# First attention layer: products with the values in one group every second step

## The chip, the cores and the metric

The kernel runs on the 8 cores of one Trainium2 chip (two dies, cores 0 to 3 and 4 to 7). Every core runs the same program on its own share of the work, and nothing is exchanged between them. The metric is the time of the slowest core in microseconds (us).

Engine names are those of the profile: PE is TensorE (PEld its weight loads), DVE VectorE, ACT ScalarE, POOL GpSimd, SP the sync engine that issues nearly all DMAs. PE writes its results to PSUM; DVE and ACT read them there. Each engine runs its own instructions strictly in the order in which they are written.

## What is computed

Two transformer layers. Each adds the results of an attention and of a feed-forward branch to its input. The first layer, cut to what matters here:

```python
xn = _layernorm(x)
latent = xn @ w_kv_down
k, v = split(latent @ w_kv_up)         # 16 heads of 64
q = xn @ w_q
att = softmax(causal(q @ k.T * 64 ** -0.5))
y = att @ v                            # the products with the values
x = x + y @ w_out + ffn_fp4(xn)        # tokens 1024, width 128
```

`ffn_fp4` rounds its operands to a 4-bit grid in blocks of 16. The second layer has 16 heads of width 8 with a relative bias and a feed-forward branch with ternary weights.

## The kernel before

**Tiling of the first layer.** A core holds 8 tiles of 128 tokens. The 16 heads are worked on in 8 pairs (`it` = 0 to 7), and a pair has 8 query tiles, so there are 64 units `k = 8 * it + pos`. `ORDER = [0, 7, 1, 6, 2, 5, 3, 4]` gives the query tile `i` at each position: even positions hold the small tiles 0 to 3, odd positions the large ones 7 to 4. A causal query tile `i` meets `i + 1` key tiles, so a unit's score is up to 1024 columns wide for each of its two heads.

**Life of a unit.** PE computes its scores (`scores`, L598 and the causal mask L600), DVE takes the negated maxima (L924 for a large tile, L926 for both heads of a small one), ACT the exponentials (L767), PE turns the probabilities in tiles of 128 (`turned`, L614), ACT (L779) and, for head 0 of large tiles, DVE (L936) copy them out of PSUM into `probT`. Then `product` (L631) multiplies them with the values: for each key tile two matmuls, one a head, with weights of 64 columns, each into its own half of the partitions of `ybank`. All other matmuls of this stage but these have 128 columns of weights. After four units of a pair DVE scales the four results at once (`normalise`, L952, writes `y_sb`), and PE multiplies them with `w_out` (task "out", L683); DVE adds that to `x_tok` (L963).

**Side work.** Keys and queries of the next pair are projected one 512-column half at a time (tasks "K", "Q", L574). They and the "out" tasks share a single PSUM place, the ring "side": each claims it when the one before has been read. For a "K" or "Q" half the reading takes ACT (`high`, L753, two instructions) and then DVE (`low`, L914 or L912, two instructions). The ring "half" has two places of 512 columns for the turned probabilities, the values ("V", L571), the row sums ("r", L675) and the feed-forward tiles (L690, L695, L700). The ring "wide" has two places of 1024 columns for scores.

**What sets the order.** A step `k` is written out by hand in a loop of each engine. On PE, step `k` does the scores of unit `k + 2` (head 0, or both heads of a small tile), turns the first part of unit `k`, does the products of unit `k - 1` (`BEHIND = 1`), the scores of head 1 of a large unit `k + 2`, the tasks of `half_at(k)`, the second part of the turning of a large unit `k`, and the task of `side_at(k)`. On DVE, step `k` takes the maxima of unit `k + 2`, copies, finishes the side task of step `k - 1` (`from_side`), then the second maxima, the feed-forward steps and `normalise`. The side tasks of a pair are K, K, Q, Q at positions 0 to 3, the "out" of the second half of the pair before at 4, the "out" of this pair's first half at 6. In the text P(n) is the product of unit n, and a pair of products means the two matmuls of one key tile.

`probT` has two buffers for small and two for large tiles; a copy into one waits for the product of unit `k - 4` (`pv_done`).

**After the first layer.** SP loads the bias bands of the second layer as soon as `y_free` reaches 14 (the second `normalise` of pair 6). When all engines are through with the first layer, the second begins with a long chain of DMA issues on SP (L1225 to L1239).

Of the kernel before, what the change touches and what calls it, by code (L numbers as in the profile page):

```python
# [25 lines left out]
def two_layers(nc, x, w_kv_down, w_kv_up, w_q, w_out, w_gate, w_up, w_down,  # L26
# [5 lines left out]
    PAIRS = HD // P  # L32
# [5 lines left out]
    with ExitStack() as ctx:  # L38
# [80 lines left out]
        with L0:  # L119
# [106 lines left out]

            ORDER = [0, 7, 1, 6, 2, 5, 3, 4]
            UNITS = PAIRS * TPB
            AHEAD, BEHIND = 2, 1
            STEPS0 = UNITS + 3  # L230
            assert sorted(ORDER) == list(range(TPB)) and TILES == TPB == PAIRS

            def unit(k):

                it, pos = k // TPB, k % TPB
                return it, pos, ORDER[pos], ORDER[pos] >= QT

            def score_tasks(k):
                return [("S", k, 0), ("S", k, 1)] if unit(k)[3] else [("S", k)]

            def turn_tasks(k, part):

                w = (unit(k)[2] + 1) * P
                o, e = part * BANK, min((part + 1) * BANK, w)
                if e <= o:
                    return []
                heads = [(0, 1)] if 2 * (e - o) <= BANK else [(0,), (1,)]
                return [(("T", k, part, n), a, o, e) for n, a in enumerate(heads)]
# [6 lines left out]
            def ffn_at(k):  # L255

                return [(j, k - FFN0 - FFN_EVERY * j) for j in range(TILES) if 0 <= k - FFN0 - FFN_EVERY * j <= FFN_EVERY]
            assert FFN0 + FFN_EVERY * TILES < STEPS0

# [13 lines left out]
            def side_at(k):  # L273

                it, pos = k // TPB, k % TPB
                found = []
                if pos < 4 and it + 1 < PAIRS:
                    found.append(("KKQQ"[pos], it + 1, pos % 2))
                if pos == (4 if it < PAIRS else 1) and it:
                    found.append(("out", it - 1, 1))  # L280
                if pos == 6 and k < UNITS:
                    found.append(("out", it, 0))
                return found

# [2 lines left out]
            for k in range(AHEAD):  # L287
                order["wide"] += score_tasks(k)
            for k in range(STEPS0):
                if k + AHEAD < UNITS:  # L290
# [24 lines left out]
            def freed(eng, task):  # L315
                ring, turn, s = place_of[task]
                eng.wait_ge(free[ring][s], turn + 1)
# [16 lines left out]
            def probT_at(k):  # L334
                return probT_of[unit(k)[3]][k // 2 % 2]
# [212 lines left out]
            def _(pe):  # L548
# [68 lines left out]
                def product(k, part):  # L617
                    it, pos, i, big = unit(k)
                    if part == 0:
                        if pos % QT == 0 and k:  # L620

                            pe.wait_ge(y_free, k // QT)
                        if pos == 0:
                            for h in range(2):
                                freed(pe, ("V", it, h))
                    for task, heads, o, e in turn_tasks(k, part):
                        freed(pe, task)
                    q = slice(pos % QT * P, (pos % QT + 1) * P)
                    for kt in range(part * QT, min((part + 1) * QT, i + 1)):
                        for a in range(2):  # L630
                            last = nc.tensor.matmul(ybank[a * HS:(a + 1) * HS, q], v_sb[it % 2][:, kt, a * HS:(a + 1) * HS], probT_at(k)[:, a, kt * P:(kt + 1) * P],  # L631
                                                    start=(kt == 0), stop=(kt == i), skip_group_check=True)
                    if part == int(big):
                        last.then_inc(pv_done, 1)
# [75 lines left out]
                def all_scores(k):  # L710
                    for heads in ([(0,), (1,)] if unit(k)[3] else [(0, 1)]):
                        scores(k, heads)
                for k in range(AHEAD):
                    all_scores(k)
                for k in range(STEPS0):

                    later = k + AHEAD if k + AHEAD < UNITS else None
                    if later:
                        scores(later, (0,) if unit(later)[3] else (0, 1))
                    if k < UNITS:  # L720
                        turned(k, 0)
                    if 0 <= k - BEHIND < UNITS:
                        product(k - BEHIND, 0)
                    if later and unit(later)[3]:
                        scores(later, (1,))
                    if 0 <= k - BEHIND < UNITS and unit(k - BEHIND)[3]:
                        product(k - BEHIND, 1)
                    others(half_at(k))
                    if k < UNITS and unit(k)[3]:
                        turned(k, 1)  # L730
                    others(side_at(k))

            @block1.scalar
            def _(act):
# [129 lines left out]
                def all_exponentials(k):  # L864
                    for heads in ([(0,), (1,)] if unit(k)[3] else [(0, 1)]):
                        exponentials(k, heads)
                for k in range(AHEAD):
                    all_exponentials(k)
                for k in range(STEPS0):
                    later = k + AHEAD if k + AHEAD < UNITS else None  # L870
# [13 lines left out]
            def _(dve):  # L884
# [156 lines left out]
                scale_of(0)  # L1041
                for k in range(STEPS0):
                    it, pos = k // TPB, k % TPB
                    later = k + AHEAD if k + AHEAD < UNITS else None
                    if later:
                        maxima(later, (0,) if unit(later)[3] else (0, 1))
                    if k < UNITS:
                        copy_turned(k, 0)

                    from_side(side_at(k - 1) if k else [])  # L1050
                    if later and unit(later)[3]:
                        maxima(later, (1,))
                    for task in half_at(k):
                        if task[0] == "tile down":

                            freed(dve, [earlier for m in range(k) for earlier in side_at(m)][-1])
                            side_work(task)
                            freed(dve, task)
                    if k < UNITS:
                        copy_turned(k, 1)  # L1060
                    if pos in (2, 6) and k < UNITS:
                        invert(it, pos // QT)
                    for j, d in ffn_at(k):
                        feed_forward(j, d)
                    if k in QUANT_AT:
                        stage, q = QUANT_AT[k]
                        (scale_of if stage == "scale" else spacing_of)(q)
                    tables(k)
                    if pos == 4 and k < UNITS:
                        normalise(it, 0)  # L1070
                    if pos == 0 and it:
                        normalise(it - 1, 1)


# [522 lines left out]
```

## Time and profile before

| | |
|---|---|
| Time, median of 3 runs | 617.36 us (616.23 to 618.76) |
| Span of the profiled execution, slowest core (7) | 617.7 us; other cores 611.4 to 617.2 |
| First layer's steps in it | about 38 to 372 us |
| Second layer's DMA chain, then its attention | 374 to 470 us, 470 to 617 us |
| Busy share of the span | PE 79%, DVE 55%, ACT 50%, POOL 15% |
| Busy of the profile's groups in this stage | L598 110.2 us, L614 84.5, L631 77.6 (576 pairs of products) |

The profile tells for each engine what it did when, and what ended each idle time. In the first layer's steps PE is busy nearly throughout; its idle times there add up to under 20 us. Times in rows are from the start of the span. A timeline row is: start, duration, engine, line, operation, output<-input, shape, count, and in brackets the idle time before it with what ended it. Matmuls are pipelined, so that the durations of neighbouring rows overlap: how long something takes on PE is the difference of two starts.

### The profile page before, as it was taken

How to read it: one execution, taken by the hardware profiler on the slowest of the kernel's cores; microseconds unless marked ns; L12 is line 12 of the kernel's file. 1: busy time of each engine (PE TensorE's matmuls, PEld its weight loads, DVE VectorE, ACT ScalarE, POOL GpSimd, SP SyncE). 2: the span in 40 equal slices, each digit the busy share in tenths (PEclk: the TensorE clock that was granted, in tenths of full speed). 3: DMA queues.
4: the chain of work that ended last, by engine and by line, in shares of the span. 5: the costliest groups of instructions: out<-in, count | busy, mean ns of one | idle time of the engine just before them, and what ended most of it. 6: DMA issues, size and time to landing. Idle time of an engine off the chain costs nothing. (4 is left out here: it accounts for less than half of the span.)

```text
span 617.7 us, 9203 instructions; the slowest of 8 cores (611.4 to 617.7 us)
## 1 busy us (share of the span) xinstructions
PE 488.7 (79%) x3629; PEld 328.7 (53%) x3629; DVE 341.0 (55%) x522; ACT 308.4 (50%) x617; POOL 93.6 (15%) x100
## 2 busy tenths in 40 slices
PE   2799889999989999999999994300005999999996
PEld 1457766867767778778778772200002543535342
DVE  3469568577486686767686735100004884847500
ACT  1567567666566676675766642300000045464664
POOL 1015343016044110303011116000000000000000
PEclk9869899999989999999999996855555699999999
DMA  8502004002011020020110772030149400000000
GB/s 215 122 12 70 1 7 97 11 2 70 0 25 46 1 69 2 1 70 1 42 28 3 153 166 34 24 62 25 37 142 142 61 1 2 1 1 2 2 1 17
DMA packets 26820, 27.30 MB, mean 44 GB/s; under 512 B 11050, under 2 KB 21202, under 8 KB 26650
## 3 DMA queue, kind: packets, MB, share of 16 engines
q1 hardware_dynamic: 26682, 26.62, 19.8%
q8 instruction: 29, 0.48, 0.3%
q10 hardware_dynamic: 96, 0.10, 0.1%
q14 instruction: 13, 0.11, 0.1%
HBM read 15.52 MB, written 2.76 MB: 30 GB/s over the span
## 5 line engine op out<-in xcount | busy, mean ns | idle before, releaser
L1450 ACT ACTIVATE pT<-slot 128x1024 f32<-128x1024 f32 x64 | 63.9, 1026 | 148.8 <-PE slot L1352 140.9
L1499 DVE TENSOR_REDUCE nm_half<-slot 128x2 f32<-128x1024 f32 x64 | 75.1, 1221 | 106.9 <-PE slot L1332 103.0
L598 PE MATMUL slot<-k_st,q_st 128*128 128x512 f32 (+3 forms) x384 | 110.2, 407 | 4.7 <-DMA k_st<-k_st 4.1
L767 ACT ACTIVATE prob<-slot,negmax 128x1024 f32<-128x1024 f32 (+7 forms) x128 | 94.2, 742 | 19.1 <-DVE negmax L926 12.8
L1327 PE MATMUL slot<-ks_all,qs_all 64*128 64x512 f32 x128 | 35.4, 560 | 79.5 <-DMA qs_all<-q_rows 78.7
L924 DVE TENSOR_REDUCE negmax<-slot 128x1 f32<-128x1024 f32 (+3 forms) x64 | 65.4, 1022 | 50.1 <-PE slot L600 49.5
L614 PE MATMUL slot<-ident,prob 128*128 128x128 f32 x576 | 84.5, 282 | 8.5 <-ACT xqT L803 3.2
L779 ACT ACTIVATE probT<-slot 128x512 f32<-128x512 f32 (+2 forms) x112 | 59.1, 544 | 61.9 <-PE slot L614 61.5
L598 PEld LDWEIGHTS slot<-k_st,q_st 128*128 128x128 f32 x384 | 65.3, 198 | 28.5 <-issue 19.7
L631 PE MATMUL yspace<-probT,v_sb 128*64 128x128 f32 x1152 | 77.6, 280 | 2.4 <-DVE y_sb L952 2.4
L614 PEld LDWEIGHTS slot<-ident,prob 128*128 128x128 f32 x576 | 64.3, 145 | 15.5 <-ACT r_sb L818 5.0
L631 PEld LDWEIGHTS yspace<-probT,v_sb 128*64 128x64 f32 x1152 | 62.1, 137 | 13.4 <-issue 10.3
L1327 PEld LDWEIGHTS slot<-ks_all,qs_all 64*128 64x128 f32 x128 | 13.5, 208 | 99.0 <-DMA qs_all<-q_rows 79.5
L926 DVE TENSOR_REDUCE negmax<-slot 128x2 f32<-128x256 f32 (+3 forms) x32 | 25.9, 810 | 26.4 <-PE slot L600 26.2
L936 DVE COPY probT<-slot 128x512 f32<-128x512 f32 (+1 forms) x48 | 31.7, 660 | 6.1 <-PE slot L614 5.9
L1363 PE MATMUL yspace<-pT,v_all 128*32 128x512 f32 x256 | 34.1, 604 | 0.8 <-ACT pT L1450 0.8
L533 POOL TENSOR_TENSOR he<-hu,gu 128x352 f32<-128x352 f32 x8 | 7.5, 935 | 164.7 <-DVE hu L977 164.7
L1346 PE MATMUL slot<-qs_all,ks_all 64*128 64x512 f32 x128 | 29.9, 479 | 2.9 <-DVE nm_half L1499 2.6
L600 PE MATMUL slot<-causal,identb 128*128 128x128 bf16 x128 | 30.3, 237 | 0.0
L1352 PE MATMUL slot<-band,flip 128*128 128x240 f32 (+2 forms) x160 | 27.6, 295 | 0.0
L1352 PEld LDWEIGHTS slot<-band,flip 128*128 128x128 f32 x160 | 20.9, 189 | 10.9 <-issue 10.9
L767 ACT ACTIVATION_READ_ACCUMULATOR prob<-slot,negmax 128x1 f32 x128 | 26.3, 206 | 0.0
(211 smaller groups left out, 613.8 us busy)
## 6 DMA issues: line engine op xcount, KB each, us to landing
k_st<-k_st SPq DMA_DIRECT2D x32, 256.0 KB, 4.0
band<-x_vals SPq DMA_DIRECT2D x1, 2048.0 KB, 18.5
band<-x_vals SPq DMA_DIRECT2D x1, 1792.0 KB, 23.0
ks_all<-k_rows SPq DMA_DIRECT2D x4, 384.0 KB, 11.5
ks_all<-zero_row SPq DMA_DIRECT2D x2, 736.0 KB
wkv_all<-in_L_attn_w_kv_up_dram SPq DMA_DIRECT2D x1, 1024.0 KB, 10.7
k_rows<-k_out SPq DMA_DIRECT2D x2, 512.0 KB, 13.8
qs_all<-zero_row SPq DMA_DIRECT2D x2, 384.0 KB
```

Source lines behind the costliest of these rows:

```text
L598: nc.tensor.matmul(ps[:, base + o:base + o + m], q_st[it % 2][a][:, i * P:(i + 1) * P], k_st[it % 2][a][r][:, o:o + m], start=(r == 0), st ...
L614: last = nc.tensor.transpose(ps[:, x0:x0 + P], prob_at(k)[:, a, c:c + P], ident[:, :])
L631: last = nc.tensor.matmul(ybank[a * HS:(a + 1) * HS, q], v_sb[it % 2][:, kt, a * HS:(a + 1) * HS], probT_at(k)[:, a, kt * P:(kt + 1) * P], ...
L767: op = nc.scalar.activation(prob_at(k)[:, a, 0:w], at_slot(task)[:, base:base + w], ACT.Exp, bias=negmax[:, pos, a:a + 1], accum_out=sums[ ...
L779: frees(nc.scalar.activation(probT_at(k)[:, heads[0]:heads[-1] + 1, o:e], src, ACT.Copy), task)
L924: nc.vector.tensor_reduce(negmax[:, pos, a:a + 1], at_slot(task)[:, 0:w], AX.X, ALU.max, negate=True).then_inc(neg_ready, 1)
L936: frees(nc.vector.tensor_copy(probT_at(k)[:, heads[0], o:e], at_slot(task)[:, 0:e - o]), task)
L1327: last = nc.tensor.matmul(ps[:, a * BANK:(a + 1) * BANK], qs_all[own, z, p, i * P:(i + 1) * P], ks_all[own, z, p, h * BANK:(h + 1) * BANK] ...
L1352: last = nc.tensor.matmul(ps[:, a * BANK + o:a * BANK + o + w], turning[:, :], band[:, 4 * z + 2 * hp + a, k, x:x + w], start=False, stop= ...
L1363: last = nc.tensor.matmul(ymain[32 * j:32 * j + 32, :], v_all[:, kt, 4 * z + j, :], pT[j // 2][kt % PT_DEEP][:, j % 2, :], start=(kt == 0) ...
L1450: freeing(nc.scalar.activation(pT[hp][kt % PT_DEEP][:, :, :], ring(("x", z, n))[:, :].rearrange("p (j t) -> p j t", t=BANK), ACT.Exp), ("x ...
L1499: freeing(nc.vector.tensor_reduce(nm_half[:, h, :, p * QT + i], ring(("m", z, u))[:, :].rearrange("p (a t) -> p a t", t=BANK), AX.X, ALU.m ...
```

## The change

The products are no longer done in every step. In every odd step `k`, at the place of the first product part, PE now does the product of the small unit `k - 3` and both parts of the product of the large unit `k - 2`. An even step has none. Everything that hangs on the products moves by one position: `normalise` from 4 to 5 and from 0 to 1 of the next pair, the "out" of a pair's first half from 6 to 7, the last "out" by one step, and there is one more step at the end.

```diff
-            AHEAD, BEHIND = 2, 1
-            STEPS0 = UNITS + 3
+            AHEAD = 2
+            STEPS0 = UNITS + 4
...
-                if pos == (4 if it < PAIRS else 1) and it:
+                if pos == (4 if it < PAIRS else 2) and it:
                     found.append(("out", it - 1, 1))
-                if pos == 6 and k < UNITS:
+                if pos == 7 and k < UNITS:
                     found.append(("out", it, 0))
...
                     if k < UNITS:
                         turned(k, 0)
-                    if 0 <= k - BEHIND < UNITS:
-                        product(k - BEHIND, 0)
+                    if k % 2 and 0 <= k - 3 < UNITS:
+
+                        product(k - 3, 0)
+                        product(k - 2, 0)
+                        product(k - 2, 1)
                     if later and unit(later)[3]:
                         scores(later, (1,))
-                    if 0 <= k - BEHIND < UNITS and unit(k - BEHIND)[3]:
-                        product(k - BEHIND, 1)
                     others(half_at(k))
...
-                    if pos == 4 and k < UNITS:
+                    if pos == 5 and k < UNITS:
                         normalise(it, 0)
-                    if pos == 0 and it:
+                    if pos == 1 and it:
                         normalise(it - 1, 1)
```

PE at position 2, the step between the two tasks on which the side ring turns: before, from the projection of the second key half (`latT,wkv_all`) over the scores of a small unit and its turning to the projection of the first query half (`xnT,wq_all`).

```order
L574 MATMUL yspace<-latT,wkv_all 128x512
L598 MATMUL slot<-k_st,q_st 128x384 x2
L600 MATMUL slot<-causal,identb 128x128
L598 MATMUL slot<-k_st,q_st 128x384 x2
L600 MATMUL slot<-causal,identb 128x128
L614 MATMUL slot<-ident,prob 128x128 x4
L631 MATMUL yspace<-probT,v_sb 64x128 x16
L574 MATMUL yspace<-xnT,wq_all 128x512
```

Now:

```order
L574 MATMUL yspace<-latT,wkv_all 128x512
L598 MATMUL slot<-k_st,q_st 128x384 x2
L600 MATMUL slot<-causal,identb 128x128
L598 MATMUL slot<-k_st,q_st 128x384 x2
L600 MATMUL slot<-causal,identb 128x128
L614 MATMUL slot<-ident,prob 128x128 x4
L574 MATMUL yspace<-xnT,wq_all 128x512
```

The 16 matmuls of the large unit have gone from between the two side tasks; they stand in the next, odd step, in one group with 2 of the small unit before it.

PE at the end of position 7 and at position 0 of the next pair, before: the row sums, the rest of the turning, the scores of the next small unit, its turning, a product and the first key half.

```order
L675 MATMUL slot<-ident,rwide 128x128 x4
L614 MATMUL slot<-ident,prob 128x128 x2
L598 MATMUL slot<-k_st,q_st 128x256 x2
L600 MATMUL slot<-causal,identb 128x128
L598 MATMUL slot<-k_st,q_st 128x256 x2
L600 MATMUL slot<-causal,identb 128x128
L614 MATMUL slot<-ident,prob 128x128 x2
L631 MATMUL yspace<-probT,v_sb 64x128 x10
L574 MATMUL yspace<-latT,wkv_all 128x512
```

Now:

```order
L675 MATMUL slot<-ident,rwide 128x128 x4
L614 MATMUL slot<-ident,prob 128x128 x2
L683 MATMUL yspace<-wo_all,y_sb 128x128 x4
L598 MATMUL slot<-k_st,q_st 128x256 x2
L600 MATMUL slot<-causal,identb 128x128
L598 MATMUL slot<-k_st,q_st 128x256 x2
L600 MATMUL slot<-causal,identb 128x128
L614 MATMUL slot<-ident,prob 128x128 x2
L574 MATMUL yspace<-latT,wkv_all 128x512
```

The "out" task (L683) has come in one step ahead of the key projection that claims its place, and the product between has gone.

DVE at the same place (positions 7 and 0), before: second maxima, two feed-forward instructions, the maxima of the small unit, `normalise`, and the work of position 1.

```order
L963 TENSOR_TENSOR x_tok<-yspace,x_tok 128x256 x2
L924 TENSOR_REDUCE negmax<-slot 128x1
L360 TENSOR_SCALAR he<-hu 128x352
L362 TENSOR_SCALAR he<-he 128x352
L926 TENSOR_REDUCE negmax<-slot 128x2
L952 TENSOR_TENSOR y_sb<-yspace,r_sb 128x512
```

Now (the lines of DVE's code are one higher in the changed kernel):

```order
L925 TENSOR_REDUCE negmax<-slot 128x1
L360 TENSOR_SCALAR he<-hu 128x352
L362 TENSOR_SCALAR he<-he 128x352
L927 TENSOR_REDUCE negmax<-slot 128x2
L964 TENSOR_TENSOR x_tok<-yspace,x_tok 128x256 x2
L925 TENSOR_REDUCE negmax<-slot 128x1
```

The addition of "out" now stands behind the maxima of the small unit.

## Rows read from the trace of the kernel before

**Rows 1.** Cores: span of the slowest, mean granted clock of TensorE.

```profile
core 7: 617.7 us, clock 0.897
```

**Rows 2.** Stretches: from:to, length, busy time (count) by engine, clock, DMA.

```profile
core 7: us, PE busy (x) PEld busy (x) DVE busy (x) ACT busy (x) POOL busy (x), PEclk, DMA share, GB/s
...
100.00:370.00 270.00, 261.01 (x2266) 203.30 (x2265) 185.02 (x288) 175.24 (x409) 55.88 (x56) 0.99 0.19 44
```

**Rows 3.** Waits of PE, 38 to 372 us: us in total, times, longest.

```profile
PE slot L614 <- ACT xqT L803: 3.2, 1, 3.2
...
PE yspace L631 <- DVE y_sb L952: 2.4, 2, 2.1
PE yspace L574 <- DVE k_st L914: 2.2, 4, 0.8
PE slot L669 <- POOL wd_raw L372: 1.9, 1, 1.9
```

**Rows 4.** Timeline of PE around one product group, pair 3, position 7.

```profile
208.01 1.17 PE L598 MATMUL slot<-k_st,q_st 128*128 128x512 f32 x4
...
209.09 1.04 PE L614 MATMUL slot<-ident,prob 128*128 128x128 f32 x8
210.06 1.09 PE L631 MATMUL yspace<-probT,v_sb 128*64 128x128 f32 x16
211.09 1.20 PE L598 MATMUL slot<-k_st,q_st 128*128 128x512 f32 x4
...
212.20 0.60 PE L675 MATMUL slot<-ident,rwide 128*128 128x128 f32 x4
212.64 0.38 PE L614 MATMUL slot<-ident,prob 128*128 128x128 f32 x2
212.78 0.48 PE L598 MATMUL slot<-k_st,q_st 128*128 128x256 f32 x2
```

**Rows 5.** Timeline of PE, position 2 of pair 5.

```profile
262.60 0.61 PE L614 MATMUL slot<-ident,prob 128*128 128x128 f32 x4
263.14 1.97 PE L631 MATMUL yspace<-probT,v_sb 128*64 128x128 f32 x32
...
265.50 1.12 PE L574 MATMUL yspace<-xnT,wq_all 128*128 128x512 f32 x2
```

**Rows 6.** Timeline of DVE at the same place.

```profile
262.80 0.96 DVE L926 TENSOR_REDUCE negmax<-slot 128x2 f32<-128x768 f32 x1 [0.40 <-PE slot L600]
264.05 1.39 DVE L914 TENSOR_TENSOR k_st<-yspace,k_st 64x512 fp32r<-64x512 f32 x2 [0.29 <-ACT k_st L753]
```

**Rows 7.** Timeline of PE, position 4 of pair 2.

```profile
148.88 1.75 PE L631 MATMUL yspace<-probT,v_sb 128*64 128x128 f32 x28
...
151.56 1.06 PE L683 MATMUL yspace<-wo_all,y_sb 128*128 128x128 f32 x8
```

**Rows 8.** Timeline of DVE at the same place.

```profile
148.33 1.23 DVE L926 TENSOR_REDUCE negmax<-slot 128x2 f32<-128x1024 f32 x1 [1.73 <-PE slot L600]
149.59 1.39 DVE L912 SCALAR_TENSOR_TENSOR q_st<-yspace,q_st 64x512 fp32r<-64x512 f32 x2
```

**Rows 9.** Timeline of PE, position 0 of pair 5.

```profile
254.07 0.41 PE L614 MATMUL slot<-ident,prob 128*128 128x128 f32 x2
...
255.65 1.13 PE L574 MATMUL yspace<-latT,wkv_all 128*128 128x512 f32 x2
```

**Rows 10.** Timeline of DVE, from position 5 of pair 4 to position 0 of pair 5.

```profile
244.46 2.35 DVE L977 RECIPROCAL hu<-eg 128x352 f32<-128x352 f32 x1
...
251.79 0.75 DVE L963 TENSOR_TENSOR x_tok<-yspace,x_tok 128x256 f32<-128x256 f32 x2
...
254.59 0.68 DVE L926 TENSOR_REDUCE negmax<-slot 128x2 f32<-128x512 f32 x1
```

**Rows 11.** Stretches of core 7 and of core 5 behind a wait of 2.1 us.

```profile
176.00:180.00 4.00, 3.90 (x18) 3.20 (x19) 3.96 (x7) 1.26 (x3) 0.37 (x1) 0.62 0.00 0
...
176.00:180.00 4.00, 3.66 (x20) 2.38 (x21) 3.96 (x7) 1.70 (x3) 0.33 (x1) 1.00 0.00 0
```

## The prediction, made before the changed kernel had run

> **What bounds the kernel now.** I read the views in this order. The cores first: the slowest one, core 7, has a span of 617.7 us [rows 1], 0.3 us above the median of the three timed runs (617.36 us), so I add the sum to 617.7 and take 0.3 off at the end. Then the stretches: between 100 and 370 us, nearly all of the changed stage, PE is busy for 261 of 270 us, DVE for 185 and ACT for 175 [rows 2]. PE sets the pace there, and what it is spared counts in full as long as nothing else becomes late. Then the waits of PE in this stage [rows 3]: one of 3.2 us behind a copy of ACT, one of 1.9 us for POOL (both in the first nine steps), 2.4 us in two waits for `y_sb`, and four waits, 2.2 us together, of the side task L574 for DVE's L914. The last row matters most: a chain over ACT and DVE already arrives at PE's side tasks with nothing to spare.
>
> **What the change saves on PE.** The number of products stays at 576 pairs; that of groups falls from 64 to 32. What a group costs beside its products is read from one of 8 pairs [rows 4]. Eight transposes start at 209.09 and the group at 210.06, 0.97 us later. Where scores follow transposes directly, two of them take 0.14 (212.64 to 212.78); with six more at 0.11 that makes 0.80 for eight. Entering costs 0.17. The group lasts 1.03 until the scores start; two groups of 8 and 16 pairs last 1.09 and 1.97 [rows 4, 5], so a pair is 0.11 and 8 pairs are 0.87: leaving costs 0.16. The scores behind it take 1.11 to the next transposes, and 1.08 without a group ahead (208.01 to 209.09): 0.03. In all about 0.35 us a group, at most 32 * 0.35 = 11.2 us.
>
> Not all of it can be had. The first nine steps hold two long waits [rows 3] that come from DVE and POOL chains. Up to there the savings go into the waits, and new waits too. But the products of units 6 and 7, done before the second wait until now, then stand behind it: 18 pairs, +2.0. Step 3 also gets P(0) and P(1), 18 pairs and 2.3 us, where it had P(2), 4 pairs and 0.8: DVE's chain to the first wait begins behind that step's turning, so I put the start 1.5 us later (between 0 and 3). Behind the second wait 56 groups become 29: -27 * 0.35 = -9.5. In the last steps, which have no scores, the last two products and `normalise` follow one another openly: +0.5.
>
> The waits for `y_sb` go (-2.4): `normalise` and the first product that overwrites its input are now two steps apart on PE, not one.
>
> **What the change uncovers.** This decides it. Every even step loses its product of 5 to 8 pairs, 0.9 to 2.1 us with its group cost, and in an even step PE stands ahead of a side task that must wait for the reader of the one before. On DVE that reader stands behind the maxima of the small unit whose scores PE has just written, so it can't be early, however much time DVE had before.
>
> Position 2, first query half behind second key half. The scores are complete at about 262.7; DVE takes the maxima (0.96), is held for ACT's copy by 0.29, and its two subtractions (1.39) end at 265.44 [rows 6]. PE starts L574 at 265.50 [rows 5]: no slack at all, with 16 pairs (16 * 0.11 + 0.35 = 2.1 us) between. Without these PE is there 2.1 us earlier and waits. Since the longer group of the odd step lets DVE catch up ahead of this chain, 0.2 us may come off; `normalise` (0.7) moves into the same stretch of DVE, where it just fits. I take 1.9 us for each of five pairs (1 to 5; pair 0 lies ahead of the first long wait, and pair 6 has feed-forward tiles between): +9.5. Bounds 1.0 (if the chain comes 1 us sooner) and 2.1.
>
> Position 4, "out" behind second query half. Maxima 1.23 and subtractions 1.39 of DVE, end 150.98 [rows 8]; PE starts L683 at 151.56 [rows 7], so 0.6 slack against 14 pairs, 1.9 us. That leaves 1.3; in other pairs the slack is between 0.1 and 1.3 by the same reading. 1.2 us for five pairs (one has feed-forward tiles there): +6.0. Bounds 0.5 and 1.8.
>
> Position 0, first key half behind "out" of the first half. Here the side task itself has moved one step nearer to its follower. Behind the small scores DVE now has the maxima (0.68) and then both additions of "out" (0.75 together) [rows 10], 1.5 us with the starts; PE has only the transposes, 0.34 [rows 9], and some 0.1 more. Wait about 1.2 to 1.3, where there was none, in pairs 1 to 6; in pair 1 it is hidden by the wait for POOL. In pair 3 a reciprocal of 2.35 us [rows 10] stands on DVE ahead of these maxima (step 23): it caused the 2.1 us wait for `y_sb` of today and makes this one 2.9. 4 * 1.3 + 2.9 = +8.1. Bounds 0.8 and 2.0 for each of the four.
>
> Position 6 has no side task any more. PE reaches the next large scores earlier; the exponentials that free their place end 0.2 us too late by the same comparison: 6 * 0.2 = +1.2, from 0 to 0.5 each.
>
> No other order changes what is late. SP's bias bands are asked for a step later, some 5 us nearer to the end of the stage; they were there early, and I take 0, at most +2. POOL's order stays.
>
> **The clock.** Behind the 2.1 us wait for `y_sb` core 7 had a mean clock of 0.62 over 4 us, which is a part at 1.2 GHz, the lower of its two levels; core 5 kept 2.4 GHz after the same wait [rows 11]. The new waits of 2 us and more (about six) will be followed by such falls now and then. On core 7 the fall cost about 0.5 to 1 us against core 5. Three more of them at 1 us: +3.0, between 0 and 12.
>
> **Sum.** -9.5 + 2.0 + 1.5 + 0.5 - 2.4 + 9.5 + 6.0 + 8.1 + 1.2 + 3.0 = +19.9 us. 617.7 + 19.9 - 0.3 = 637.3; I say 637.
>
> **The rivals.** (1) The groups are what counts, and the waits stay small: DVE and ACT have idle time, so the chains come sooner when PE calls for them. For it: the two are busy only two thirds of the stage [rows 2]. Against it: the chain starts with scores that PE itself writes in the same even step, so their idle time can't be used for it. Price: all terms of uncovered waits and of the clock are 0, 617.7 - 9.5 + 2.0 - 2.4 - 0.3 = 607.5; with all 32 groups and nothing lost at the start, 604. The Trainium skill, "TensorEngine Tiling (Array Packing)", Key Properties, has it that a change of the tiling mode drains the engine, while a change between tiles of one mode doesn't; by this rule alone, half as many changes make the kernel faster. Rows 4, with 0.35 us a group, agree with it.
>
> (2) Half covered: the chains come about 1 us sooner everywhere. Then position 2 costs 5 * 1.0, position 4 5 * 0.5, position 0 4 * 0.8 + 1.5, the clock 0, the start 0: 617.4 - 9.4 + 12.2 = 620, or 614 to 628 around it.
>
> (3) The clock falls behind most of the new waits, and the slower PE work makes the chains longer in turn: up to 12 us for it and the upper bounds of the waits (+9): 617.4 + 19.9 + 9 + 9 = 655. The Trainium skill, "TensorE: Matmul & The Clock Gate", HAM oscillation, describes kernels whose idle times between bursts of matmuls bring the clock down again and again. Rows 11 show one core of two doing so; no row shows it repeated.
>
> **How the numbers follow.** My forecast (628 to 648): 0.64. Rival 1 (603 to 611): 0.09. Rival 2 (614 to 628): 0.15. Rival 3 (648 to 662): 0.12. The likeliest is 637. The range 618 to 652 leaves out rival 1, the lower third of rival 2 and the upper part of rival 3, together about 0.2. A measurement can tell about 0.5% (3 us) from no change: faster than 614.3 has 0.10, within 0.5% 0.06, slower 0.84.
>
> **What would show it.** PE: L631 in 32 groups, none in an even step, with the scores 0.35 us a group sooner over two groups. The waits of PE: L574 <- DVE L915 (L914 now) at position 2, about ten us over five or six times; L683 <- DVE L913 at position 4, about 6 us; L574 <- DVE L964 at position 0, about 8 us; L631 <- `y_sb` gone. The stage should end 17 to 22 us later (now at about 372), and the second layer should be as long as before. It is wrong if these waits are below 0.5 us each, then rival 1 holds; the clock term is wrong if the slowest core shows no more halved stretches than before between 70 and 370 us.

## The result, and the profile after

| | before | after |
|---|---|---|
| Median (runs) | 617.9 us (6) | 652.8 us (6) |
| Lowest | 616.2 us | 647.8 us |
| Ratio, 95% interval | 1 | 1.053 [1.046, 1.059] |
| Core 7 of the profiled execution | 617.7 us | 642.1 us |
| Slowest core of it | core 7 | core 2, 655.0 us |

The forecast was 637, with 618 to 652. The sign is right, the size is 16 us short: the median lies 0.8 us above the range, and the lowest time is still 11 us above the forecast. In three of the six runs (647.8 to 648.8 us) the cores of both dies are alike, while in the other three (656.7 to 662.0 us), the profiled one among them, two cores of a die ran longer at a lower clock, so that the cost of the change is read from the 648 us, +30, and from cores which kept out of it. The cores of the profiled execution, as in [rows 1]:

```profile
core 2: 655.0 us, clock 0.856
core 3: 652.8 us, clock 0.859
...
core 5: 645.9 us, clock 0.887
...
core 7: 642.1 us, clock 0.898
```

The waits of PE on core 7 of the changed kernel, from 30 us on, to be laid beside [rows 3] (lines of DVE and ACT are one higher; us in total, times, longest):

```profile
PE yspace L574 <- DVE k_st L915: 13.3, 6, 2.8
PE yspace L574 <- DVE x_tok L964: 7.7, 5, 2.7
...
PE slot L614 <- ACT xqT L804: 3.5, 1, 3.5
...
PE slot L669 <- POOL wd_raw L372: 2.4, 1, 2.4
PE yspace L683 <- DVE q_st L913: 2.3, 4, 0.9
PE slot L571 <- ACT probT L780: 2.1, 5, 0.4
PE slot L654 <- ACT probT L780: 2.0, 1, 2.0
```

The reader is to see two rows of the same matmul, L574, 21 us together where there were 2.2; that the waits of L631 for `y_sb` are gone; and a small new kind, waits for ACT's copies into `probT`.

**Position 2 of pair 5**, from the timeline of core 7, PE and DVE in one list, to be laid beside [rows 5, 6]:

```profile
285.09 0.61 PE L614 MATMUL slot<-ident,prob 128*128 128x128 f32 x4
285.29 0.96 DVE L927 TENSOR_REDUCE negmax<-slot 128x2 f32<-128x768 f32 x1 [0.22 <-PE slot L600]
285.53 0.49 PE L695 MATMUL slot<-ident,hb 128*128 128x128 f32 x3
286.23 1.39 DVE L915 TENSOR_TENSOR k_st<-yspace,k_st 64x512 fp32r<-64x512 f32 x2
...
287.68 1.12 PE L574 MATMUL yspace<-xnT,wq_all 128*128 128x512 f32 x2 [1.65 <-DVE k_st L915]
```

From the turning (L614) to the end of the subtractions the chain takes 2.5 us; before it took 2.8. DVE has no faster way to go: it waits for PE's scores, takes the maxima and subtracts. PE needs 0.9 us until it wants the place, and waits for the rest.

**Position 0 of pair 5**, beside [rows 9, 10]:

```profile
274.91 0.39 PE L614 MATMUL slot<-ident,prob 128*128 128x128 f32 x2
275.11 0.69 DVE L927 TENSOR_REDUCE negmax<-slot 128x2 f32<-128x512 f32 x1 [0.83 <-PE slot L600]
...
275.72 0.74 DVE L964 TENSOR_TENSOR x_tok<-yspace,x_tok 128x256 f32<-128x256 f32 x2
...
276.52 1.12 PE L574 MATMUL yspace<-latT,wkv_all 128*128 128x512 f32 x2 [1.22 <-DVE x_tok L964]
```

**Position 4 of pair 2**, beside [rows 7, 8]. Here ACT stops PE too: the projection of the values (L571) claims the place in the ring "half" that ACT is still copying out.

```profile
157.76 0.83 PE L614 MATMUL slot<-ident,prob 128*128 128x128 f32 x6
...
157.96 1.22 DVE L927 TENSOR_REDUCE negmax<-slot 128x2 f32<-128x1024 f32 x1 [2.28 <-PE slot L600]
158.47 0.87 ACT L780 ACTIVATE probT<-slot 128x384 f32<-128x384 f32 x2
159.01 1.16 PE L571 MATMUL slot<-wkv_all,latT 128*128 128x128 f32 x8 [0.43 <-ACT probT L780]
159.22 1.39 DVE L913 SCALAR_TENSOR_TENSOR q_st<-yspace,q_st 64x512 fp32r<-64x512 f32 x2
...
160.75 1.13 PE L683 MATMUL yspace<-wo_all,y_sb 128*128 128x128 f32 x8 [0.58 <-DVE q_st L913]
```

**The clock.** Stretches of core 7 behind the two waits of 2.7 us that end at 148.35 and 183.38, and of core 2 (columns as in [rows 2]; the third number from the end is the granted clock):

```profile
148.00:152.00 4.00, 3.65 (x33) 2.80 (x35) 3.21 (x8) 2.23 (x6) 2.14 (x3) 1.00 0.86 220
152.00:156.00 4.00, 3.58 (x40) 2.95 (x37) 2.67 (x4) 1.30 (x4) 4.00 (x3) 1.00 0.03 7
...
183.00:187.00 4.00, 3.62 (x11) 2.35 (x12) 1.93 (x6) 1.91 (x6) 1.85 (x3) 0.62 0.01 4
```

```profile
140.00:180.00 40.00, 35.39 (x255) 26.99 (x253) 23.88 (x37) 21.74 (x48) 13.11 (x11) 0.81 0.11 28
```

A wait of 2.7 us was followed by full speed (2.4 GHz) once and by a part at 1.2 GHz the other time. Core 2 ran at 0.81 of full speed for the whole of its stretch. By the records of the granted clock, each of the seven falls on core 7 begins between 0.1 us ahead of the end of a wait of 2.0 to 3.5 us and 1.2 us behind it (waits that end at 61.0, 81.6, 98.1, 112.4, 183.4, 196.4 and 241.9); two more waits of 2.0 and 2.7 us, at 44.6 and 148.4, have none behind them.

**One sum for all kernels.** I take the stage from the start of its first turning to the start of its last "out" and write down its length, PE's waits in it (all above 0.05 us), and the time at 1.2 GHz in it from the trace's records of the granted clock. Length, less the waits, less half of the time at 1.2 GHz, is then PE's own work at full speed. If that rest is the same wherever PE's work is the same, the three terms explain the time. It is, within 1.3 us: 308.6 to 309.9 for the kernels with 32 groups (without added work), 314.8 to 315.6 for those with the groups of the kernel before, 317.7 and 317.8 where a group is cut in two. The Trainium skill, "TensorE: Matmul & The Clock Gate", Terms, counts the penalty of a gated stretch in the same way (its time by one less the share of the clock), and the traces agree. A fall is counted if it reaches into the stage; on some cores one began ahead of it. In us, at cores that were never at 0.81 in the stage:

| kernel | groups | length | waits | at 1.2 GHz (falls) | rest |
|---|---|---|---|---|---|
| before, core 7 | 64 | 338.4 | 17.0 | 13.2 (3) | 314.8 |
| before, core 5 | 64 | 339.2 | 17.8 | 12.8 (2) | 315.1 |
| after, core 7 | 32 | 367.2 | 45.6 | 23.9 (7) | 309.6 |
| after, core 5 | 32 | 369.1 | 45.5 | 30.0 (7) | 308.6 |
| even_group, core 7 | 32 | 333.3 | 19.7 | 9.2 (2) | 309.0 |
| even_split, core 7 | 64 | 338.8 | 16.5 | 9.0 (2) | 317.7 |
| after_split, core 7 | 64 | 368.1 | 41.7 | 17.1 (4) | 317.8 |
| after_out6, core 7 | 32 | 360.7 | 40.6 | 20.5 (5) | 309.9 |
| after_fill, core 7 | 32 | 361.9 | 31.5 | 6.8 (2) | 327.0 |
| after_short_chain, core 7 | 32 | 359.4 | 40.5 | 20.0 (5) | 308.9 |
| before_short_cover, core 7 | 64 | 337.5 | 27.3 | 10.2 (3) | 305.0 |
| before_short_cover, core 0 | 64 | 342.0 | 26.5 | 23.0 (5) | 304.0 |
| before_out7, core 7 | 64 | 334.2 | 16.9 | 3.4 (1) | 315.6 |

From before to after the length of the stage grows by 28.8 us on core 7 and 29.9 on core 5: waits +28.6 and +27.7, clock +5.4 and +8.6, PE's work -5.2 and -6.5. Of the time at 1.2 GHz, 6.4 us on core 7 of the kernel before belong to a fall that began ahead of the stage; the changed kernel has none such on that core, and on core 5 both have one (5.9 and 6.0 us). Without these, the time at 1.2 GHz rises from 6.8 to 23.9 us on core 7 and from 6.9 to 24.0 on core 5: what the new waits bring is 17.1 us of it on either core, which costs 8.6 us. Behind the stage neither core takes longer than before (core 7: 617.7 less 372.4 us is 245.3, now 642.1 less 400.2 is 241.9).

### The profile page after: what moved, and what is told of

Same layout as the page of the kernel before. It is cut to its first block and busy times, and to the rows that moved or that the text cites. A ratio compares the mean times of both kernels' runs of the same rounds, so it can differ in the third digit from the quotient of the medians.

```text
span 655.0 us, 9203 instructions; the slowest of 8 cores (641.7 to 655.0 us)
## 1 busy us (share of the span) xinstructions
PE 504.7 (77%) x3629; PEld 344.9 (53%) x3629; DVE 340.1 (52%) x522; ACT 309.5 (47%) x617; POOL 93.7 (14%) x100
## 5 line engine op out<-in xcount | busy, mean ns | idle before, releaser
L598 PE MATMUL slot<-k_st,q_st 128*128 128x512 f32 (+3 forms) x384 | 117.4, 428 | 5.0 <-DMA k_st<-k_st 3.8
L614 PE MATMUL slot<-ident,prob 128*128 128x128 f32 x576 | 89.3, 293 | 8.5 <-ACT r_sb L819 2.7
L598 PEld LDWEIGHTS slot<-k_st,q_st 128*128 128x128 f32 x384 | 69.8, 211 | 32.6 <-issue 21.7
L614 PEld LDWEIGHTS slot<-ident,prob 128*128 128x128 f32 x576 | 68.1, 150 | 15.9 <-ACT r_sb L819 4.8
L631 PE MATMUL yspace<-probT,v_sb 128*64 128x128 f32 x1152 | 74.8, 287 | 0.0
L631 PEld LDWEIGHTS yspace<-probT,v_sb 128*64 128x64 f32 x1152 | 66.7, 144 | 6.0 <-issue 5.5
L533 POOL TENSOR_TENSOR he<-hu,gu 128x352 f32<-128x352 f32 x8 | 7.5, 935 | 192.0 <-DVE hu L978 192.0
L1347 PE MATMUL slot<-qs_all,ks_all 64*128 64x512 f32 x128 | 29.9, 479 | 2.9 <-DVE nm_half L1500 2.6
L1353 PE MATMUL slot<-band,flip 128*128 128x240 f32 (+2 forms) x160 | 27.7, 295 | 0.0
## 6 DMA issues: line engine op xcount, KB each, us to landing
band<-x_vals SPq DMA_DIRECT2D x1, 2048.0 KB, 17.8
```

Of the source, the lines that this page charges most:

```text
L598: nc.tensor.matmul(ps[:, base + o:base + o + m], q_st[it % 2][a][:, i * P:(i + 1) * P], k_st[it % 2][a][r][:, o:o + m], start=(r == 0), st ...
L614: last = nc.tensor.transpose(ps[:, x0:x0 + P], prob_at(k)[:, a, c:c + P], ident[:, :])
L1353: last = nc.tensor.matmul(ps[:, a * BANK + o:a * BANK + o + w], turning[:, :], band[:, 4 * z + 2 * hp + a, k, x:x + w], start=False, stop= ...
```

## The experiments

All are timed beside the kernel before, which had 618.6 to 618.9 us in these series. "Ratio" is to it, with its 95% interval. The changed kernel's time to lay beside them is its lowest, 647.8 us (three runs within 1 us of it).

**1. The group in the even steps.** Grouping alone, with the products of the two units before, `normalise` and "out" as before:

```diff
-                    if 0 <= k - BEHIND < UNITS:
-                        product(k - BEHIND, 0)
+                    if k % 2 == 0 and 0 <= k - 2 < UNITS:
+                        product(k - 2, 0)
+                        product(k - 1, 0)
+                        product(k - 1, 1)
...
-                    if 0 <= k - BEHIND < UNITS and unit(k - BEHIND)[3]:
-                        product(k - BEHIND, 1)
```

> The 32 groups of products stand in the even steps (small unit k-2, large unit k-1), between the turning and the side task; normalise and out stay at the positions of the kernel before. Theory A (the loss comes from side tasks in even steps that have lost the products ahead of them): the waits of L574 for L914 at position 2 and for out at position 0 are as small as before, the groups save 32 * 0.35 = 11 us and the y_sb waits of 2.4 us go; odd steps lose a small product of 0.6 to 1.2 us ahead of the second key and query halves, some 3 us of new waits: 605 to 610 us. Theory B (one large group instead of small ones is itself bad, by what queues behind it on DVE and ACT): 625 us or more. Theory C (a group costs nothing beside its products): 615 to 620.

Measured: 613.2 us, ratio 0.991 [0.988, 0.994]. It has the 32 groups of the changed kernel and beats both kernels. Theory A has the cause (the chain stays covered, and theory B's 625 us is far off), but not the 605 to 610 us: the groups save 5.8 us of work and not 11, and the waits as a whole are 2.7 us longer. Position 2 of pair 5, in its timeline of PE:

```profile
255.30 0.61 PE L614 MATMUL slot<-ident,prob 128*128 128x128 f32 x4
255.84 2.19 PE L631 MATMUL yspace<-probT,v_sb 128*64 128x128 f32 x36
257.96 0.55 PE L695 MATMUL slot<-ident,hb 128*128 128x128 f32 x3
258.34 1.02 PE L574 MATMUL yspace<-xnT,wq_all 128*128 128x512 f32 x2
```

The group stands where the chain runs, 2.1 us of it, and L574 starts with no wait. Its waits of PE:

```profile
PE yspace L574 <- DVE k_st L914: 2.8, 9, 0.9
...
PE slot L614 <- DVE probT L936: 2.1, 1, 2.1
```

The second row is what is late next. In pair 3 DVE has a reciprocal of 2.35 us, is then held for 1.5 us by two POOL instructions (L533, L535) that read its result, and does `normalise` after that and the copy (L936) two instructions later. In the kernel before, PE waits 2.1 us for the `y_sb` of this chain [rows 3]; here it waits as long for the copy. So taking the wait for `y_sb` away gained nothing by itself.

**2. The same with the group cut in two.** `product(k - 2, 0)` moves ahead of the turning, nothing else:

```diff
+                    if k % 2 == 0 and 0 <= k - 2 < UNITS:
+                        product(k - 2, 0)
                     if k < UNITS:
                         turned(k, 0)
                     if k % 2 == 0 and 0 <= k - 2 < UNITS:
-                        product(k - 2, 0)
                         product(k - 1, 0)
```

> The kernel with the groups in even steps (613.2 us), but each small product stands ahead of the step's turning and the large one behind it: 64 groups again, the same products in the same steps, the same chain from the second scores to the next side task. It prices 32 groups with little else moved. Theory A (0.35 us a group): +11 us, 624. Rival (a group costs nothing beside its products, even_group was faster by other things): 613 to 615. The split of the changed kernel's group gave only +3 to +4 us, with 4.4 us less of waits and fewer falls of the clock; if that is what hid the price there, it shows here.

Measured: 619.6 us, ratio 1.003 [1.001, 1.005]. The work of PE is 8.7 us longer by the table for 32 more groups, 0.27 us each; 3.2 us of waits went into it. That lies between what theory A (624) and its rival (613 to 615) said: a group has a price, but less than 0.35. The gain of even_group is thus the grouping, and all of it is lost when the groups are cut.

**3. The changed kernel with its group cut in two.**

```diff
                         product(k - 3, 0)
-                        product(k - 2, 0)
-                        product(k - 2, 1)
                     if later and unit(later)[3]:
                         scores(later, (1,))
+                    if k % 2 and 0 <= k - 3 < UNITS:
+                        product(k - 2, 0)
+                        product(k - 2, 1)
```

> The changed kernel with the group of every odd step in two: the small unit's products where they are, the large unit's behind the scores of head 1. 64 groups again, none in an even step. Same waits on the side ring. If a group costs 0.35 us beside its products: 648 + 11 = 659 us. If the price of a group is an artefact of how the starts are read: 648 us. If the scores of head 1 come sooner and the chain to the side task with them (by up to 2 us in every odd step, 28 times with a side task in the step behind): below 640, in spite of the groups.

Measured: 653.0 us (lowest 651.9), ratio 1.058 [1.053, 1.062]. Work +8.2 us (0.26 a group), waits -3.9, clock -3.4: the stage of core 7 is only 0.9 us longer than in the changed kernel. What its profiled execution is longer by lies in the second layer, where six cores, core 7 among them, were at 0.81 of full speed for 58 to 64 us (behind the stage core 7 takes 248.9 us, against 241.9). So the 653 us can't be held against the three times that were expected; the price of a group is read from the stage. The gain that the change was to bring is in it, and is small beside what it uncovers.

**4. "Out" back at position 6.**

```diff
-                if pos == 7 and k < UNITS:
+                if pos == 6 and k < UNITS:
                     found.append(("out", it, 0))
```

> The changed kernel with the out task of a pair's first half back at position 6, nothing else. Theory A: the five waits of L574 for DVE L964 (7.6 us on every core looked at) go, with at most 1 us of new waits at position 6; 648 - 7 = 641 us, and 2 us less if the falls of the clock behind these waits go too. Rival (the place of out doesn't matter, since the wait only moves to the next thing late on DVE): 646 to 650.

Measured: 646.6 us (lowest 643.8), ratio 1.041 [1.038, 1.044]. The 7.7 us for `x_tok` are gone, and 2.7 of them come back in other rows; the waits on core 7:

```profile
PE yspace L574 <- DVE k_st L915: 14.2, 7, 2.8
...
PE slot L669 <- POOL wd_raw L372: 3.1, 1, 3.1
...
PE yspace L683 <- DVE y_sb L953: 1.3, 1, 1.3
```

The 641 us of theory A were not reached, and the falls of the clock didn't go: core 0, the slowest in the profiled execution, was at 1.2 GHz for 33.3 us of the stage, more than any core of the changed kernel (30.1).

**5. "Out" at position 7 in the kernel before.** The same number the other way, with the products in their old places:

```diff
-                if pos == 6 and k < UNITS:
+                if pos == 7 and k < UNITS:
                     found.append(("out", it, 0))
```

> The kernel before with one number changed: the "out" of a pair's first half is done at position 7 instead of 6, as in the changed kernel; the products stay where they are. It parts two readings of the 7.7 us that PE waits for x_tok at position 0 of the changed kernel. Reading A (the order of the side tasks alone makes the wait): the same wait of 1.2 to 2.7 us appears here in each of five pairs, and the kernel is 6 to 8 us slower than before. Reading B (mine: the task has moved nearer, and the cover between has gone; only both together make a wait): at position 0 the product of the unit before still stands between the small unit's turning and the key projection, 10 matmuls in a group, 10 * 0.11 + 0.35 = 1.4 us, which covers four of the five waits whole (1.2 to 1.3 us) and leaves 1.3 of the 2.7 us; the wait for x_tok is 1 to 2 us in all, the time within 0.4% of before.

Measured: 618.1 us, ratio 0.9995 [0.997, 1.002]. Reading B holds. One wait is left of the five:

```profile
PE yspace L574 <- DVE x_tok L963: 1.5, 1, 1.5
```

The 1.5 us are made up for by the waits for `y_sb` (0.6 us instead of 2.4), so that PE waits 16.9 us in all, as before. The move of "out" costs nothing while a product of 1.4 us stands between; without the product it brings waits of 7.7 us, 5.0 net of what comes back in experiment 4.

**6. Less work, less cover.** In the kernel before, the product of the large unit of position 1, which stands at position 2, does 4 of its 16 matmuls, the rest being left out:

```diff
-                    for kt in range(part * QT, min((part + 1) * QT, i + 1)):
+                    few = pos == 1
+                    for kt in ([part * QT] if few else range(part * QT, min((part + 1) * QT, i + 1))):
...
```

> The kernel before, with the product of the unit at position 1 (query tile 7) cut from 16 matmuls to 4 (key tiles 0 and 4 only; the others are left out of the result). It stands at position 2 between the second key half and the first query half. 12 * 0.11 = 1.3 us less PE work a pair, 10.5 us in all. Theory A (a chain over ACT and DVE arrives there with no slack): pairs 0 to 5 give it all back as waits of L574 for L914 (+1.2 us each), 2 to 3 us are gained by pairs 6 and 7: 614 to 616 us. If PE alone sets the pace: 607.

Measured: 622.1 us, ratio 1.006 [1.002, 1.009]. PE does 9.8 us less, and the kernel is 3 us slower, where theory A had 614 to 616. Its waits came: in pairs 0 to 5 those of L574 are 1.2 to 2.1 us, together 7.9 more than before (7.2 expected). Another 2.4 us of waits elsewhere and the clock were not foreseen. Waits on core 7, and position 2 in its timeline:

```profile
PE yspace L574 <- DVE k_st L915: 10.1, 7, 2.1
```

```profile
259.82 0.66 PE L632 MATMUL yspace<-probT,v_sb 128*64 128x128 f32 x8
260.41 0.55 PE L696 MATMUL slot<-ident,hb 128*128 128x128 f32 x3
260.73 1.39 DVE L915 TENSOR_TENSOR k_st<-yspace,k_st 64x512 fp32r<-64x512 f32 x2 [0.30 <-ACT k_st L754]
...
262.18 1.13 PE L574 MATMUL yspace<-xnT,wq_all 128*128 128x512 f32 x2 [1.23 <-DVE k_st L915]
```

This is position 2's mechanism by itself, with one group kept and neither `normalise` nor "out" moved: of the 1.3 us that each product gives up, the wait takes all. On top comes the clock: core 0 was at 1.2 GHz for 23.0 us in this kernel, core 7 for 10.2.

**7. More work, more cover.** The changed kernel with the small unit's transposes repeated, four times in all at position 2 and five times at position 0 (the same results are written again):

```diff
+                FILL = {0: 5, 2: 4}
...
-                                last = nc.tensor.transpose(ps[:, x0:x0 + P], prob_at(k)[:, a, c:c + P], ident[:, :])
+                                for _ in range(FILL.get(pos, 1)):
+                                    last = nc.tensor.transpose(ps[:, x0:x0 + P], prob_at(k)[:, a, c:c + P], ident[:, :])
```

> The changed kernel with idle work put where PE waits: at position 2 the 4 transposes of the small unit are each done 4 times (+1.3 us of PE a pair), at position 0 the 2 transposes 5 times (+0.9 us). Results are the same. In all 8 * 2.2 = 17 us more of PE. Theory A: it all fits into waits of 1.2 to 2.8 us, but for pairs 0, 6 and 7: 648 + 3 to 5 = 652. If the clock's falls behind these waits cost some 6 to 8 us as theory D has it (5 to 7 falls of 3.4 us on every core of the changed kernel, 1 or 2 before): the falls go, and it is 643 to 647, faster than without the extra work. If the waits aren't slack of PE: 665.

Measured: 646.7 us (lowest 641.9, which is the profiled one), ratio 1.042 [1.038, 1.046]. This is what was expected if the falls of the clock go; five of its six runs (641.9 to 647.5 us) are below every run of the changed kernel, by 0.3 us at the least. In the profiled execution PE does 17.4 us more and the stage of core 7 is 5.3 us shorter: waits -14.1, clock -8.6. In the waits (lines three or four higher):

```profile
PE yspace L574 <- DVE k_st L918: 5.7, 6, 1.5
...
PE yspace L574 <- DVE x_tok L967: 3.3, 5, 1.8
```

Work and waits together are 3.3 us longer; that the stage is shorter comes from the clock alone, 6.8 us at 1.2 GHz against 23.9. In the three runs of 646.1 to 647.5 us two to six cores have a mean clock of 0.886 to 0.890, where the profiled one has 0.902 to 0.908, so less was gained there; which part of the kernel lost it isn't known.

**8. A shorter chain.** The changed kernel with DVE's subtractions (`low`) on 256 of 512 columns from pair 2 on, so that the other columns' low parts are left out:

```diff
-                    ps, cols = at_slot((kind, it, h)), slice(h * BANK, (h + 1) * BANK)
+                    n = BANK // 2 if it > 1 else BANK
+                    ps, cols = at_slot((kind, it, h)), slice(h * BANK, h * BANK + n)
...
```

> The changed kernel with the two subtractions of DVE for keys and queries (L913, L915) done on 256 of the 512 columns for pairs 2 to 7; the rest of the low parts is left as it was, so that the scores' low bits are not the reference's. Each pair of subtractions takes 0.5 to 0.6 us less. Theory A (DVE's chain behind the small scores sets the wait): the waits of L574 for L915 fall by 0.5 us in 5 pairs, those at position 4 by as much, K1 and Q1 gain nothing: 4 to 5 us, 644 us, and some more if a fall of the clock goes with them. Rival (ACT's two conversions ahead of it, L754, end last): under 1 us, 647 to 649.

Measured: 640.6 us, ratio 1.035 [1.033, 1.038], 3 us less than theory A had. On core 7 the waits fall by 5.1 us and the stage by 7.8; 2.0 of that is the clock. The rows:

```profile
PE yspace L574 <- DVE k_st L916: 10.7, 6, 2.2
PE yspace L574 <- DVE x_tok L965: 7.7, 5, 2.7
```

The wait of L683 for `q_st` has gone from 2.3 us to 0.4, and that for `x_tok`, which doesn't depend on `low`, has not moved. So the chain over DVE that the prediction names is what these waits end with. Each of the five waits for `k_st` in pairs 1 to 5 is 0.53 us shorter (2.2 instead of 2.8, and down to 1.1 instead of 1.7); as expected, since the two subtractions take 0.85 us for 256 columns and 1.39 for 512. The wait of pair 0, where nothing is left out, is 0.1 longer. The rival (ACT ends last, under 1 us) is out.

## Why the prediction was right, and where it was short

A slip in the text ahead of it first: what is called a pair of products and priced at 0.11 us is one matmul, which the trace records twice. The steps' counts (16, 14, 8) are matmuls, and their prices stand. Only the "5 to 8 pairs, 0.9 to 2.1 us" of the even steps are key tiles, 10 to 16 matmuls, so that 0.9 should be 1.4; no term of the sum uses it.

**Position 2 (+9.5): right.** 13.3 us now against 2.2, so +11.1 [rows 3]. The single waits on core 7 in pairs 1 to 5 are 2.8, 2.7, 2.2, 2.0 and 1.7, together 11.3, where these places had 2.0: +9.3. One of 2.0 in pair 0, which I had left to the first nine steps, is the sixth. Experiments 6 and 8 show the mechanism alone.

**Position 0 (+8.1): right.** 7.7 us, four waits of 1.2 to 1.3 and one of 2.7 behind the reciprocal. Experiments 4 and 5 show that it needs both the move of "out" and the lost product.

**Position 4 (+6.0): right in kind, too large.** L683 waits 2.3 us where it waited 0.3, in four pairs. Another 2.1 us stand one task earlier, at L571 for ACT's copy. That is 4.1. The prediction read only DVE's chain and missed that ACT's copies no longer have a product beside them.

**Not foreseen: ring "half".** For the same reason PE waits for `probT` ahead of the feed-forward tiles. L654 is the largest with 2.0 us; with single waits of 0.5 to 0.7 at L659, L664, L690, L695 and L700 it makes 5.0 us, where there was 0.3. My terms for the start (+2.0, +1.5, and 1.7 us of savings that I let go into waits there, 5.2 in all) stand where the trace has 0.8 more in the two long waits of [rows 3], the 2.0 of pair 0, and these 4.7: 7.5 us, not 5.2, and for other reasons.

**The `y_sb` waits (-2.4): gone, as said.** In the changed kernel the reciprocal that their chain begins with shows up at position 0, priced there.

**Position 6 (+1.2): hardly there.** In the stage L598 waits for ACT four times where it didn't before, three times 0.09 us and once 0.34, together 0.6. (A wait of 1.1 us stands ahead of the first turning, where the kernel before has 0.6.)

The waits together: -2.4 + 9.5 + 6.0 + 8.1 + 1.2 + 5.2 + 0.5 = 28.1 predicted, 28.6 measured on core 7. That the sum fits to 0.5 us is in part luck: position 4 and position 6 brought 2.5 us less than predicted, the start and the ring "half" 2.3 more. But the waits decided the sign, and positions 2 and 0, the larger part of them, are right one by one.

**What was mis-sized first: the price of a group.** "In all about 0.35 us a group, at most 11.2 us." By the table the 32 groups fewer are worth 5.2 to 6.5 us, 0.16 to 0.20 each; even_group, with the same number, gives 5.8. Cutting groups in the two pairs of experiments 2 and 3 gives 0.26 and 0.27. The prediction read one group at one place, from differences of 0.1 us between neighbours that vary as much themselves (four score matmuls take 1.08 or 1.11 us there). Short by about 5 us. Why a group of the kernel before costs less than one of the cut kernels is open: they have other neighbours, and no run varies these alone.

**What was mis-sized second: the clock.** "Three more of them at 1 us: +3.0." The new waits brought five more falls of 3.4 us on core 7 and on core 5 (one of 6.8 us counted as two), on each 17.1 us more at 1.2 GHz, which makes 1.7 us a fall; on core 7 6.4 us of a fall from ahead of the stage dropped out at the same time. So the term is +5.4 on core 7 and +8.6 on core 5. The slowest core sets the time, and in each execution one has a clock like that of core 5, so its value counts. The fault was both in the number of falls and in their price, which I took from the difference of two cores behind a single wait. Short by 2 to 6 us.

The two make up 8 to 10 of the 11 us between 637 and 648. The stage ends 27.8 us later on core 7, where 17 to 22 were expected.

**The rivals.** Rival 1 (groups alone, 604 to 607) fell. The Trainium skill, "TensorEngine Tiling (Array Packing)", Key Properties, has it that a change of the tiling mode drains the engine. The traces agree that changes cost time: even_group, with half as many as even_split, is 1.2% faster. But it doesn't help when the groups leave the steps that they covered. Rival 2 (half covered) fell with the sizes of the waits. Rival 3 (655) was nearest in number, and both 648 and the median lie in its interval of 648 to 662, which had a chance of 0.12, against 0.64 for the forecast's 628 to 648. Its mechanism came in part: on core 7 seven of the nine waits of 2.0 us or more are followed by a fall, so that the clock's cost is within its 12 us; its second half, waits at their upper bounds, did not come.

## What to carry to other kernels

Matmuls on the busiest engine that don't depend on the step they stand in are cover for the chains of other engines. Before moving them, write down for each task that claims a shared buffer where its reader's chain starts and ends. If that chain starts with PE's own output, idle time of DVE or ACT can't shorten it, and removed work turns into waiting one for one (experiment 6) or worse. Group them in the steps where PE has the least else to do ahead of such a task, here the even ones: the same 32 groups gave 613.2 us in the even steps, and 648 us at best in the odd ones, where `normalise` and "out" moved with them ("out" at its old place: 643.8 at best).

## What the runs showed of the hardware

**The waits of 2 to 3.5 us cost more than their length here.** The 28 us of new waits came with 17.1 us more at 1.2 GHz behind them, which cost 8.6 us, so that they cost 1.3 times their own time. In its profiled execution after_fill did 17.4 us more work than the changed kernel, most of it in the waits of PE, and was faster, since its time at 1.2 GHz fell from 23.9 to 6.8 us. before_short_cover had both: 9.8 us less work, 10.3 us more waits, and on core 0 nearly 10 us more at 1.2 GHz than the kernel before on its core 7. Which wait is followed by a fall differs from wait to wait and from core to core; the stretches of core 7 above show both outcomes behind 2.7 us.

**A third clock.** Cores 2 and 3 of the changed kernel were at 0.81 of full speed for 129 us of the stage, cores 0 and 1 of the same die never; in before_short_cover it was cores 4 and 5, for 148 us. On all four it ended at 179 to 181 us, in the middle of the stage. In the second layer cores 6 and 7 of even_group were there for 62 us, and in after_split all four cores of one die and cores 0 and 1 of the other for 58 to 64 us. The row of core 4 of before_short_cover:

```profile
100.00:140.00 40.00, 39.65 (x287) 30.80 (x287) 23.65 (x38) 24.93 (x59) 4.79 (x6) 0.81 0.12 29
```

The Trainium skill, "TensorE: Matmul & The Clock Gate", Seeing it yourself, has a peak-current limiter that takes a whole die to 13/16 once a third core on it runs dense matmuls. The level agrees; that the whole die falls was so in one die of after_split only, while in the others two of four cores showed it. It made the stage of core 2 longer by 9 to 11 us (378.0 against 367.2 and 369.1). By the sum above its work grew by 17 us, of which 5 went into waits (40.6 us instead of 45.6), and the rest is fewer us at 1.2 GHz. 3/16 of the 129 us would be 24; 16 of the 129 us were waits, on which the clock costs nothing, and that leaves 21. What makes up the last 4 us is open.
